# Waits for single GELU chunks, two places for turned rows, an early table load, and another order of VectorE's work at causal borders

## The diff under test

It has five parts. The second layer waits for the GELU of each piece ahead of the first tile's matmul with it, where it waited for all six ahead of the tile. Turned and scaled rows go by turns into `x_full` and into the place of `k_signed`, and ScalarE waits for the place of two turns ago. ScalarE issues a GELU of one column at the start of each even expert. At causal borders the rows of the next group are turned in slots 0 and 1 (were 1 and 2). In VectorE's order the layer norm's statistics of slots 0 and 1 stand ahead of the fills, the aggregates are in slot 4 (was 2), and the choice of experts has a lag of 13 slots (was 12).

```diff
@@ -54,7 +54,7 @@
 MAG_VALUE = (10, 14)
 CAU_PROJ = (4, 7, 10, 13)
 CAU_VALUE = (5, 6, 12, 15)
-XT_SLOT = {"cau": (1, 2)}
+XT_SLOT = {"cau": (0, 1)}
 EMBED_LATE = (0, 9, 9, 5, 2, 0, 0, 0)
 EARLY_PROJ, EARLY_VALUE = {1: (9, 10, 10, 11, 12, 13)}, {0: (14, 15), 1: (14, 15)}
 FOLD_PASS, FOLD_SLOT = GROUPS - 4, 6
@@ -85,7 +85,7 @@
     return None, None
 
 
-LAGS = {"ctx": 5, "ctxT": 7, "out": 9, "scale": 10, "norm": 12, "keep": 13}
+LAGS = {"ctx": 5, "ctxT": 7, "out": 9, "scale": 10, "norm": 13, "keep": 13}
 LAST_LAGS = {"ctx": 5, "ctxT": 6, "out": 8, "scale": 8, "norm": 10, "keep": 10}
 lags_of = lambda number: LAST_LAGS if number == 2 * GROUPS - 1 else LAGS
 
@@ -366,6 +366,7 @@
                                               high_hot_at[:, :].rearrange("p (b n) -> p b n", b=BLOCKS).bitcast(F32)),
                                              CHUNKS)]
         hidden = raw.rearrange("p (u f t) -> p u f t", u=2, f=FF_CHUNKS)
+        x_whole = [x_full[:, :, :], k_signed[:, 0, :].rearrange("p (c t) -> p c t", c=2)]
         OUT_RING = 5
         slot_y = z_t[:, :, :].rearrange("p c t -> p (c t)")[:, 0:OUT_RING * HID].rearrange(
             "p (t d) -> p t d", t=OUT_RING)
@@ -1032,14 +1033,14 @@
                 t0, nt = CHUNKS[c]
                 if c == 0:
                     pe.wait_ge(pj_loaded[u], 16 * r + 16)
-                for i in range(FC_RING):
-
-                    pe.wait_ge(gelu_done[i], e * 6 + 2 * c + 3)
                 for t in range(t0, t0 + nt):
                     i, n = y_place(e, t)
                     pe.wait_ge(y_free[i], n + 1)
                     tok = slice(128 * (t - t0), 128 * (t - t0) + 128)
                     for f_ in range(FF_CHUNKS):
+                        if t == t0:
+
+                            pe.wait_ge(gelu_done[f_ % FC_RING], e * 6 + 2 * c + f_ // FC_RING + 2)
                         last = pe.matmul(ps_y[i][:, 0:HID], hidden[:, c % 2, f_, tok], pj_w_sb[:, u, f_, :],
                                          start=(f_ == 0), stop=(f_ == FF_CHUNKS - 1))
                     last.then_inc(y_full[i], 1)
@@ -1240,12 +1241,12 @@
 
                     if m == 0:
                         act.wait_ge(ex_turn_free[0], e * TURNS[0] + 1)
-                    else:
-                        before, n = turn_place(e, m - 1)
+                    elif m > 1:
+                        before, n = turn_place(e, m - 2)
                         act.wait_ge(ex_turn_free[before], n + 2)
                     by_part = ps_x[i].rearrange("p (t c k) -> p c t k", t=2, c=2)
                     for part in range(2):
-                        last = sc.activation(x_full[:, part, :].rearrange("p (t k) -> p t k", t=2),
+                        last = sc.activation(x_whole[m % 2][:, part, :].rearrange("p (t k) -> p t k", t=2),
                                              by_part[:, part, :, :], ACT.Identity,
                                              bias=ln_c[:, 6 + part:7 + part], scale=ln_c[:, 4 + part:5 + part])
                     last.then_inc(ex_whole, 1)
@@ -1260,6 +1261,8 @@
                                   bias=fc_bias[:, e, f_:f_ + 1]).then_inc(gelu_done[i], 1)
 
             def expert(e, u, more):
+                if u == 0:
+                    sc.activation(one_exp[:, :], ln_c[:, 0:1], ACT.Gelu)
                 gelus(e, 0)
                 whole_x(e, 1)
                 if more:
@@ -1563,7 +1566,7 @@
                     for s in (2 * slot, 2 * slot + 1):
                         last = ve.bn_stats(stats[:, s, :], resid[:, GROUP * g + s, :])
                     last.then_inc(stats_done, 1)
-                elif slot == 2:
+                elif slot == 4:
                     dve.wait_ge(stats_done, 2 * g + 2)
                     for s in range(GROUP):
                         last = ve.bn_aggr(moments[:, s, :], stats[:, s, :])
@@ -1619,6 +1622,8 @@
                     for n, at in ((ready, slot), (before, slot + STEPS)):
                         if n == 2 * GROUPS - 1 and due("norm", at, n) is not None:
                             order_experts(cau, n - GROUPS, due("norm", at, n))
+                    if coming is not None and coming >= GROUPS and slot < 2:
+                        causal_input_step(coming - GROUPS, slot)
                     for n, fl in fills_of(p, slot):
                         fill(n, fl)
                     if now is not None and now < GROUPS and slot >= 13:
@@ -1632,7 +1637,7 @@
                     g, at = embedding_due(p, slot)
                     if g is not None:
                         embedding_step(g, at)
-                    if coming is not None and coming >= GROUPS:
+                    if coming is not None and coming >= GROUPS and slot >= 2:
                         causal_input_step(coming - GROUPS, slot)
                 if p == GROUPS - 2:
                     split_weights_low(cau_w_loaded, cau_w_high, cau_w_split, cau)
@@ -1734,10 +1739,10 @@
                         tok = slice(128 * (2 * m - t0), 128 * (2 * m - t0) + 256)
 
                         dve.wait_ge(ex_whole, e * (CAP_TILES // 2) + m + 1)
-                        ve.tensor_copy(x_hi[:, :, tok], x_full[:, :, :]).then_inc(ex_high, 1)
+                        ve.tensor_copy(x_hi[:, :, tok], x_whole[m % 2]).then_inc(ex_high, 1)
                         dve.wait_ge(ex_high, e * (CAP_TILES // 2) + m + 1)
-                        ve.tensor_tensor(x_lo[:, tok], x_full[:, 0, :], f(x_hi[:, 0, tok]), ALU.subtract)
-                        ve.tensor_tensor(x_hi[hl, 1, tok], x_full[hl, 1, :], f(x_hi[hl, 1, tok]),
+                        ve.tensor_tensor(x_lo[:, tok], x_whole[m % 2][:, 0, :], f(x_hi[:, 0, tok]), ALU.subtract)
+                        ve.tensor_tensor(x_hi[hl, 1, tok], x_whole[m % 2][hl, 1, :], f(x_hi[hl, 1, tok]),
                                          ALU.subtract).then_inc(ex_turn_free[m % 2], 1)
 
                 def add_bias(e, u, c):
```

## The computation

```python
# embedding -> one magnitude attention -> causal attention -> mixture of experts
h = layernorm(word[ids] + domain[dom] @ proj_w.T + type + pos)          # [32, 128, 192]
x = layernorm(h)
sr = (qr @ kr.T + qi @ ki.T) * scale; si = (qi @ kr.T - qr @ ki.T) * scale   # 12 heads of 16
h = h + softmax(sqrt(sr*sr + si*si)) @ v
x0 = layernorm(h); x = x0
x = x + (softmax(causal(q @ k.T / 4)) @ v) @ attn_proj_w + attn_proj_b   # q, k, v from layer_norm(x)
z = layer_norm(x)
logits = z @ w_g                       # 8 experts, top 2 of each token, 1280 places an expert
for each expert e:                     # xb: the tokens that chose e, [1280, 192]
    hid = gelu(xb @ fc_w[e] + fc_b[e])           # [1280, 768]
    out_e = hid @ pj_w[e] + pj_b[e]              # [1280, 192]
x = x + weighted sum of the two chosen experts' rows
return h + x
```

## Baseline

| what | value |
|---|---|
| median of 3 runs | 1051.43 us (1050.2 to 1053.76) |
| profiled execution, its own time | 1051.13 us |
| its span in the profile | 1049.2 us, granted clock 0.923 |
| busy, of the span | TensorE 908.2 us (87%), VectorE 655.2 (62%), ScalarE 653.3 (62%), GpSimd 486.0 (46%) |
| 480 to 550 us, causal attention | TensorE busy 65.91 of 70 us, VectorE 51.92, ScalarE 55.81, granted clock 0.95 |
| 790 to 860 us, experts | TensorE busy 67.35 of 70 us, VectorE 29.99, ScalarE 30.70, granted clock 1.00 |
| second layer's matmul (line 1043), `ps_ring` | 672, mean 328 ns, 5.6 us idle before them |
| ScalarE's table load ahead of the first GELU | 1.28 us, from 706.66 us |

### One profiled run, no edit

One profiled execution on the slowest core, in us unless ns is written; L12 is line 12 of the kernel. 1 busy time (PEld: TensorE's weight loads), 2 busy tenths in 40 slices (PEclk: granted clock), 3 DMA queues, 4 the chain that ended last, 5 costly groups with the idle time before them and its releaser, 6 DMA issues.

```text
span 1049.2 us, 21574 instructions
## 1 busy us (share of the span) xinstructions
PE 908.2 (87%) x7038; PEld 701.6 (67%) x7038; DVE 655.2 (62%) x3050; ACT 653.3 (62%) x1382; POOL 486.0 (46%) x509
## 2 busy tenths in 40 slices
PE   2387988989988889999999998359999999999996
PEld 2354556656655556676667666258888988888885
DVE  1666889989988776766786676744334344444331
ACT  2047878979888888887788787244435344244341
POOL 7677756750110111323432234233766766667644
PEclk7578989999998989999998999559999999999999
DMA  7234233321011000011101112535645447454442
GB/s 207 52 70 76 47 69 65 53 49 38 7 27 41 23 1 2 2 37 37 37 2 37 37 38 67 89 34 92 90 84 105 78 78 109 59 101 90 51 45 31
DMA packets 63299, 59.11 MB, mean 56 GB/s; under 512 B 17471, under 2 KB 54242, under 8 KB 63202
## 3 DMA queue, kind: packets, MB, share of 16 engines
q0 software_dynamic: 25344, 27.89, 19.0%
q1 hardware_dynamic: 37666, 29.76, 11.1%
q10 hardware_dynamic: 192, 0.26, 0.1%
HBM read 35.18 MB, written 16.39 MB: 49 GB/s over the span
## 4 chain that ended last, share of the span: by engine, by line
PE 56%; DVE 16%; POOL 6%; issue 6%; SPq 6%; ACT 6%; DMA 3%; POOLq 0%; DVEq 0%; ACTq 0%
PE ps_scores L775 14%; PE ps_ring L767 9%; PE ps_ring L1043 8%; PE ps_ring L775 6%; SPq L499 5%; POOL got L589 5%; PE ps_scores L1043 4%; PE ps_ctx L902 4%; PE ps_scores L888 4%; PE ps_scores L885 3%; DVE probs L1417 2%; DVE probs L1411 2%; DMA k<-k_signed 1%; ACT x_full L1248 1%; POOL rstd L585 1%
## 5 line engine op out<-in xcount | busy, mean ns | idle before, releaser
L649 POOL DMA_INDIRECT out<-z_t,slots_now x80 | 135.6, 1695 | 103.7 <-DVE z_t L1756 84.8
L1259 ACT ACTIVATE probs<-ps_scores,fc_bias 128x512 f32<-128x512 f32 (+1 forms) x144 | 88.4, 617 | 148.5 <-PE ps_scores L775 145.2
L767 PE MATMUL ps_ring<-ident,probs 128*128 128x128 f32 x768 | 124.5, 287 | 12.5 <-ACT q L1100 5.9
L1127 ACT ACTIVATE prob_t<-ps_ring 128x512 f32<-128x512 f32 x192 | 114.3, 598 | 27.2 <-PE ps_ring L767 26.6
L1152 ACT ACTIVATE probs<-probs,neg_max 128x128 f32<-128x128 f32 x384 | 121.0, 396 | 9.8 <-DVE neg_max L1417 9.8
L1417 DVE CUSTOM_DVE_ANT_0 probs<-ps_scores,causal 128x128 f32<-128x128 f32 x384 | 88.7, 287 | 52.7 <-PE ps_scores L888 52.3
L1043 PE MATMUL ps_ring<-work,probs 128*128 128x192 f32 x672 | 115.9, 328 | 5.6 <-ACT probs L1259 5.4
L1136 ACT ACTIVATE square<-ps_scores 128x512 f32<-128x512 f32 x192 | 104.9, 600 | 23.9 <-PE ps_scores L885 19.4
L1043 PEld LDWEIGHTS ps_ring<-work,probs 128*128 128x128 f32 x672 | 109.2, 190 | 9.4 <-issue 9.4
L767 PEld LDWEIGHTS ps_ring<-ident,probs 128*128 128x128 f32 x768 | 90.4, 146 | 34.6 <-issue 13.7
L775 PE MATMUL ps_scores<-x_hi,fc_hi 128*128 128x512 f32 (+1 forms) x288 | 105.7, 372 | 7.4 <-DVE x_hi L1740 4.8
(11 more groups left out here) (227 smaller groups left out, 2106.0 us busy)
## 6 DMA issues: line engine op xcount, KB each, us to landing
k<-k_signed SPq DMA_DIRECT2D x176, 32.0 KB
work<-pj_w SPq DMA_DIRECT2D x8, 576.0 KB, 4.6
token_in<-xin SPq DMA_DIRECT2D x8, 384.0 KB, 3.5
out<-resid SPq DMA_DIRECT2D x8, 384.0 KB, 4.1
vals<-fc_w SPq DMA_DIRECT2D x8, 384.0 KB, 3.5
vals<-fc_w SPq DMA_DIRECT2D x16, 192.0 KB, 4.2
out<-z_t,slots_now POOLq DMA_INDIRECT x80, 3.6
token_in<-xin SPq DMA_DIRECT2D x8, 128.0 KB, 4.3
```

The lines of the kernel that those rows point to most:

```text
L649: gp.indirect_dma_start(out[:, :], bass.IndirectOffsetOnAxis(slots_now[:, u, 1, t:t + 1], 0), slot_y[:, o, :], None, compute_op=ALU.add).t ...
L767: return pe.transpose(dst, src, ident[0:n, 0:n])
L1127: sc.activation(prob_t[:, s % 2, :, :], src.rearrange("p (h q) -> p h q", h=4), ACT.Exp if p is mag else ACT.Copy).then_inc(ring_free[i], 1)
L1259: sc.activation(hidden[:, c % 2, f_, 0:128 * nt], ps_scores[:, i, 0:128 * nt], ACT.Gelu, bias=fc_bias[:, e, f_:f_ + 1]).then_inc(gelu_done ...
```

## A guess before measuring

The prediction took TensorE to bound both stretches, so only its idle time could be won. Terms 6 + 6 + 1 + 0.3 made 13 us, less 2 us for waits behind, giving 1040 us, range 1034 to 1047 us.

## Measured

The kernel now needs 3.0% less time.

| what | before | after |
|---|---|---|
| median of 4 runs each | 1052.57 us | 1021.33 us (1015.5 to 1022.81) |
| ratio after to before | | 0.9696, 95% interval 0.9653 to 0.9739 |
| profiled execution, its own time | 1051.13 us | 1020.74 us |
| its span, granted clock | 1049.2 us, 0.923 | 1018.8 us, 0.919 |

The kernel is faster by 31 us, 3.0%.

What follows compares the result with a forecast made beforehand.

Steps and rivals of the forecast that it cites:

- TensorE bounds both stretches: Causal stretch and experts: TensorE busy 65.91 and 67.35 of 70 us, so only its remaining idle time can be won.
- The causal borders: Between causal groups: 6 us of TensorE's 10.4 us of waits for VectorE's row minima would go.
- turning the rows earlier: Causal borders: turning rows one slot earlier takes away most of VectorE's 1.19 us of standing for x_hi.
- The second layer's waits: Experts: TensorE's 5.4 and 1.6 us of waits for the chunk's last GELU; about 6 us won.
- five matmuls cover the wait: Experts' second layer: five matmuls run ahead of the last one and cover each GELU wait, the longest 1.1 us.
- the 1.6 us: Experts' second layer: time of the five matmuls that run ahead, taken as 328 ns each.
- The second place for turned rows: Experts: takes about 1 us of the 4.8 us on x_hi, besides the first expert's 2.6 us, which stays.
- The table load: Experts: a 1.28 us load moves into ScalarE's idle time; TensorE's part of it is some 0.3 us.
- The 2 us taken off: Whole sum: 2 us deducted from 13 us for waits that come up behind those removed.
- The feared loss of 20 us: Eight causal borders: TensorE waits for ring places and x_hi, some 20 us, ending at 1064 us; slower given 0.03.

## Afterwards

### Why the gain was nearly three times the forecast

The forecast saw the right places and the right direction, summed 13 us and took 2 off. Measured were 31 us between the medians (1052.57 and 1021.33 us), and in the profiles 15.6 us in five causal borders and 20.7 us in the experts, 36 us, of which some was given back ahead of the causal stage. The main cause of the outcome is that TensorE's short waits went, and that they had cost far more than the idle time that the profile writes for them. All waits that vanished had 21 us of idle time in their rows (8.9 causal, 11.8 in the experts), of which the forecast took 13; they cost 36, since the clock fell to half behind the longest of them (at the causal borders, where TensorE goes from one group's scores to the next group's), and since matmuls overlap, so that a stop loses more than the idle time written for it (experts). The step that failed is the forecast's premise that only the idle time left in the rows can be won: it priced each wait by that time and put the clock behind it at nothing.

- **That TensorE bounds both stretches: right.** It was busy 94 to 96% of the time there, and what was won came from its waits and what followed them. VectorE and ScalarE did the same work as before (655.2 and 653.3 us busy before, 648.8 and 651.1 after).
- **The causal borders, forecast 6 us: the size was off, as the clock was left out of the sum.** The waits themselves cost about what was forecast: where a border had its wait and kept the whole clock, the period from it to the next took 33.6 us, without the wait 32.4 us, 1.2 us each, 6 us in five borders. But behind the longest wait at each of those five borders before, of 1.5 us at four and 1.25 us at the fifth, the granted clock fell to half (1.2 GHz instead of 2.4) for 3 to 7 us, 24 us in all, and the same matmuls started 0.43 instead of 0.23 us apart. The first four periods took 34.8 to 36.2 us. That is the other 9.6 of 15.6 us. It was shown from both sides: with the causal part alone (the rows turned a slot earlier and VectorE's new order) the kernel took 1036.9 us against 1052.65 and its clock stayed whole there; with ten statistics that nobody reads put ahead of VectorE's minima in the changed kernel, so that the waits came back (11.3 us in all) and the order of all else stayed, the clock fell again at four of the five borders and the kernel took 1038.7 us, where the changed kernel took 1021.33. The rows of the kernel before could have told it: the granted clock was 0.95 over the causal stretch, with TensorE busy 94%. The Trainium skill's page TensorE: Matmul & The Clock Gate (section What's actually happening) says that a monitor sets the array's clock by how busy TensorE has recently been; by that rule the trace agrees, as the fall starts 0.2 to 1.7 us after the longest wait of each of the five periods. But waits as long were followed by no fall at some borders of other runs, so the wait alone does not decide it.
- **That turning the rows earlier does most of it: right in the one profiled execution.** With that alone the kernel took 1043.16 us, and the five periods took 163.7 us against 175.3 before and 159.7 with the whole causal part, 11.6 of 15.6 us.
- **The second layer's waits, forecast 6 us of 7.0 written as idle: mis-sized, about 12 us.** The idle time counts from the modelled end of the last matmul, but the next one would have started well before that end: this layer's matmuls last 328 ns in the rows and start 163 ns apart. So a stop with 0.61 us of idle time cost 0.78 us, one with 0.20 cost 0.36, and eight stops that cost 0.2 us each had no or nearly no idle time written at all. With the waits for each piece alone the experts took 336.4 us against 347.8. That five matmuls cover the wait was right, and all 16 waits vanished, but the 1.6 us came out by luck: the forecast took one row of 328 ns for each, while each matmul of the program is two rows (960 rows for the 480 matmuls of 80 tiles), 163 ns apart, which makes 1.6 us as well. The Trainium skill's page Perfetto Trace Analysis (section Identifying the Most-Contended Engine) says that the matmul busy share is not a good measure of how close a kernel is to its roofline, because pipelined matmuls look smaller in the trace than they are. The trace agrees that it hides room: TensorE's busy share in the experts was 96% at 790 to 860 us, and the stage became 6% shorter.
- **The second place for turned rows, forecast about 1 us: 5.3 us alone, 6.9 us on top of the GELU waits.** The rows wrote 0.3 to 0.5 us of idle time ahead of the next first layer; the distance between the starts was 4.5 us and became 3.8, in each of 8 experts. And the two parts need each other: with the GELU waits alone TensorE arrives earlier at the same rows, and the distance grew to 4.8 us.
- **The table load, forecast 0.3 us: about 2 us.** The forecast took it for one load. There are three, at 706.66, 791.47 and 875.43 us, one in each pass of the loop over pairs of experts, and behind the later two TensorE stood still (0.83 us written as idle, a lost 1.1 us: the first layer of that chunk took 4.75 instead of 3.64 us). All three now fall into ScalarE's idle time, and with all else in the experts the same they were worth 2.4 us (329.5 and 327.1 us). ScalarE's timeline before, then after:

```profile
791.47 1.28 ACT L1259 ACT_TABLE_LOAD   x1 [8.15 <-PE ps_scores L775]
875.43 1.28 ACT L1259 ACT_TABLE_LOAD   x1 [8.15 <-PE ps_scores L775]
```

```profile
769.98 1.28 ACT L1265 ACT_TABLE_LOAD   x1
771.28 0.20 ACT L1265 ACTIVATE one_exp<-ln_c 128x1 f32<-128x1 f32 x1
```

- **The 2 us taken off for waits that come up behind: not found in the experts, but in the last two magnitude passes.** TensorE's idle time in the experts is gone but for the start. From the seventh magnitude group's scores to the first causal ones, however, the four kernels with the old causal order took 78.7 to 79.9 us in their profiled executions, and the three with the whole causal part 82.3, 82.4 and 85.2 us. Half clock made up 10 to 14 us of it in those four and 19 to 26 us in these three, while TensorE's idle time was the same (10.9 us before, 10.7 us after the change), so the clock took it. So some 3 us of the gain were given back there. What exactly does it (the order of the rows' turning against the attention's last products, or VectorE's statistics ahead of its fills) was not isolated; with the rows turned earlier alone it took 81.2 us, with 16 us of half clock. The remaining 3 us by which the profiled execution was later at the first causal scores are not due to the change: at the seventh magnitude group, ahead of which it alters nothing, the profiled executions stood between 294 and 303 us.
- **The feared loss of 20 us through statistics ahead of the fills: did not come.** TensorE's waits for the split of the turned rows in the causal stage are 2.5 us in all and 0.4 us at most each (0.2 us before).

### What to carry to other kernels

Price a wait of TensorE by the distance between the matmul starts around it against the same pair without a wait, not by the idle time in the row, which among the experts was 0.2 to 0.4 us short for each stop (at the causal borders it was right within 0.1 us, and the loss lay in the clock behind it). Where the granted clock of a stretch is below 1.00 though TensorE is busy nearly all the time, look which wait stands right ahead of each fall; taking it away gave back the fall too, here at five borders of five. And where a piece of work is started earlier, follow what its next wait then does: parts of a change that open two waits in a row are worth more together than singly.

### What the runs showed of the hardware that was not expected

- In a stage where TensorE was busy 94% of the time, a single stop of 1.5 us was often followed by 3 to 7 us of half clock. Not always: with stops of 1.49 us, two of five borders kept the whole clock when only the GELU waits were changed. Nor does the length of the stop decide it: the clock fell behind one of 0.98 us in the changed kernel and behind three of four of 1.30 us with the waits put back, and stayed whole behind one of 1.26 us, and behind four of 0.77 us, with the rows alone turned earlier. What decides it stays open.
- A table load of 1.28 us ahead of the first GELU of a chunk cost TensorE 1.1 us, though ScalarE had stood idle for 8.15 us just before it: the load was placed behind the wait, not ahead of it. A GELU of one column (0.20 us) ahead of the wait moved it.
